# Reordering of VectorE, ScalarE and GpSimd work, and filler matmuls at the head, in an attention and mixture-of-experts kernel

### Which function is being tuned?

```python
x = x + attention(_layernorm(x), ctx, Wq, Wkv, null_kv, Wout, ln_scale, ln_bias)   # 4 x 256 tokens of 128; 16 heads of 64; one null key
x = x + experts(_layernorm(x), router_w, router_b, w1, b1, w2, b2, ln_w, ln_b)

# attention: softmax(q k^T / 8) over 256 context keys and the null key, times v, times Wout, then a layernorm
# experts (8, each 128 -> 512 -> 128, the two best of each token count):
logits = flat @ router_w.T + router_b
topk_vals, topk_idx = jax.lax.top_k(logits, 2)
topk_w = jax.nn.softmax(topk_vals, axis=-1)
for e in range(8):
    cw = jnp.sum(jnp.where(topk_idx == e, topk_w, 0.0), axis=-1)
    y = jax.nn.gelu(flat @ w1[e].T + b1[e], approximate=False)
    out = out + (y @ w2[e].T + b2[e]) * cw[:, None]
out = _layernorm(out + hidden_states, ln_w, ln_b)
```

### Which lines change?

In `split_lo` of GpSimd, weight piece 3 goes from pass p = 3 of the last batch to p = 4, and piece 8 from p = 7 to behind the power that follows the batch. `gap(1)` goes ahead of the additions on `x_sb`. The copy of `NW` (the null value's product) goes from VectorE to ScalarE. ScalarE runs each gelu ahead of the high-part copy of the quarter before. VectorE runs `experts_input(2)` ahead of `gated(4)`, `input_transposed(1)` behind `gated(5)` instead of ahead of `gated(6)`, and `gates(1)` right behind `largest(1)`. TensorE gets nine filler matmuls on `Ob` in the head.

```diff
--- before.py
+++ after.py
@@ -384,7 +384,7 @@
                     if last and p in (3, 5):
                         tail_power(0, (p - 3) // 2)
                     if last:
-                        split_lo(*{1: (0,), 2: (1, 2), 3: (3,), 4: (), 5: (4,), 6: (5, 6, 7), 7: (8,)}[p])
+                        split_lo(*{1: (0,), 2: (1, 2), 3: (), 4: (3,), 5: (4,), 6: (5, 6, 7), 7: ()}[p])
                 if not last:
                     scale(b + 1, 2)
 
@@ -394,17 +394,17 @@
 
             gap(0)
             tail_power(1, 0)
-            split_lo(9)
+            split_lo(8, 9)
             tail_power(1, 1)
             split_lo(10, 11)
             tail_power(2, 0)
             tail_power(2, 1)
+            gap(1)
             pool.wait_ge(x1_ok, len(GROUPS))
             pool.wait_ge(xn2_ok, len(GROUPS))
             for t in range(0, TILES, 2):
                 last = pool.tensor_tensor(x_sb[:, t:t + 2, :], x1[:, t:t + 2, :], l2b[:, None, :].to_broadcast([P, 2, DIM]), ALU.add)
             last.then_inc(xb_ok, 1)
-            gap(1)
             for n, (ts, _) in enumerate(ENDS):
                 power(ts, NORMS + 2 * len(GROUPS) + n + 1)
 
@@ -493,6 +493,8 @@
             qk_part(0, 4, lead_banks[4])
             qk_part(0, 5, lead_banks[5])
             wv_part(1)
+            act.wait_ge(nw_mm, 1)
+            act.activation(NW[:, :], Rb[0:HEADS, 0:DIM], ACT.Copy).then_inc(nw_sb, 1)
             exps(0, 1, 1)
             qk_part(0, 6, lead_banks[6])
             xnT_part(1)
@@ -580,15 +582,23 @@
 
             def gelus(u):
 
-                for f in range(FC):
+                def gelu(f):
                     act.wait_ge(w1_done, FC * u + f + 1)
                     if u:
                         act.wait_ge(h_lo, FC * (u - 1) + f + 1)
                     act.activation(Hf[:, f, :], Hb[f], ACT.Gelu, bias=b1_sb[:, place(u)[0] * FC + f:place(u)[0] * FC + f + 1]).then_inc(gelu_done, 1)
+
+                def high(f):
                     if f == 0 and u > 1:
                         act.wait_ge(w2_done, u - 1)
                     act.wait_ge(gelu_done, FC * u + f + 1)
                     act.activation(Hs[:, 0, (u % 2) * FC + f, :], Hf[:, f, :], ACT.Copy).then_inc(h_hi, 1)
+
+                gelu(0)
+                for f in range(1, FC):
+                    gelu(f)
+                    high(f - 1)
+                high(FC - 1)
 
             for u in range(UNITS_E):
                 gelus(u)
@@ -682,10 +692,10 @@
                                     [[xnT[:, r, t * P:(t + 1) * P] for r in range(2)]], [[NK_s[:, r, :] for r in range(2)]])
                 last.then_inc(ns_mm, 1)
 
-            def keep_busy(n):
+            def keep_busy(n, bank=Rb):
 
                 for _ in range(n):
-                    pe.matmul(Rb[:, 0:P], ident[:, :], ident[:, :], start=True, stop=True)
+                    pe.matmul(bank[:, 0:P], ident[:, :], ident[:, :], start=True, stop=True)
 
 
             pe.wait_ge(ident_ok, 2)
@@ -698,9 +708,12 @@
             pe.wait_ge(wk_lo, 1)
             for c in range(2):
                 qk(0, c, lead_banks[c])
+            keep_busy(2, Ob)
             scores(0, 0, 0)
+            keep_busy(3, Ob)
             pe.wait_ge(nk_lo, 1)
             null_keys(range(QT))
+            keep_busy(4, Ob)
             pe.wait_ge(wq_lo, 2)
             pe.wait_ge(wk_lo, 2)
             qk(0, 2, lead_banks[2])
@@ -1073,8 +1086,6 @@
             maxima((0, 1), (0, 0))
             qk_part(0, 4, lead_banks[4])
             qk_part(0, 5, lead_banks[5])
-            dve.wait_ge(nw_mm, 1)
-            dve.tensor_copy(NW[:, :], Rb[0:HEADS, 0:DIM]).then_inc(nw_sb, 1)
             qk_part(0, 6, lead_banks[6])
             xnT_part(1)
             qk_part(0, 7, lead_banks[7])
@@ -1283,12 +1294,10 @@
             input_statistics(1)
             for u in range(UNITS_E - 1):
                 hidden(u + 1)
-                if u == 6:
-                    input_transposed(1, Rb)
-                elif u == 7:
-                    gates(1)
-                elif u == 8:
+                if u == 8:
                     gates_transposed(1)
+                if u == 4:
+                    experts_input(2)
                 gated(u)
                 if u == 0:
                     experts_input(1)
@@ -1301,12 +1310,13 @@
                     input_statistics(2)
                     split_lo(13)
                 elif u == 4:
-                    experts_input(2)
                     split_lo(14)
                 elif u == 5:
+                    input_transposed(1, Rb)
                     split_lo(15)
                 elif u == 6:
                     largest(1)
+                    gates(1)
                 elif u == 9:
                     sum_statistics(0)
                 elif u == 10:
```

### Where does the old version spend its time?

The page is one execution under the profiler, slowest core; times in us unless marked ns, Lnnn a source line. Parts: engine busy times, 40 slices in busy tenths (PEclk is TensorE's granted clock), DMA queues, the critical chain, the costliest instruction groups (busy, mean ns, idle before and its releaser), DMA issues.

```text
span 312.7 us, 5956 instructions
## 1 busy us (share of the span) xinstructions
PE 287.2 (92%) x1940; PEld 230.3 (74%) x1940; DVE 227.9 (73%) x581; ACT 223.3 (71%) x573; POOL 122.2 (39%) x215
## 2 busy tenths in 40 slices
PE   5877999999999999999999985999998979999991
PEld 5776887787787788787887763777886767877870
DVE  2798487877467775578583578786889876299886
ACT  3665577877577785678784788689999755868960
POOL 2696377524235424235422767927102610010001
PEclk9798999999999999999999999999999979999997
DMA  7910600000000000000000022422212100221220
GB/s 210 398 40 1 199 6 2 0 2 0 2 0 0 0 0 0 0 0 0 0 0 2 0 69 67 134 71 74 62 36 60 40 0 2 67 69 36 69 67 34
DMA packets 7763, 14.23 MB, mean 46 GB/s; under 512 B 944, under 2 KB 1968, under 8 KB 7744
## 3 DMA queue, kind: packets, MB, share of 16 engines
q1 hardware_dynamic: 7456, 13.67, 13.7%
q10 hardware_dynamic: 288, 0.32, 0.3%
HBM read 13.43 MB, written 0.56 MB: 45 GB/s over the span
## 4 chain that ended last, share of the span: by engine, by line
PE 63%; DVE 15%; ACT 11%; issue 6%; POOL 1%; DMA 1%; SPq 1%; DVEq 0%; ACTq 0%; POOLq 0%
PE Rb L613 20%; PE Ob L666 9%; PE Tb L653 8%; PE S L613 7%; PE S L641 7%; ACT V L587 6%; PE Tb L883 5%; DVE QK L946 4%; PE Tb L613 2%; DMA V<-in_wq 1%; ACT big L532 1%; DVE xn L961 1%; ACT QK L591 1%; ACT Pr L457 1%; DVE xn L968 1%
## 5 line engine op out<-in xcount | busy, mean ns | idle before, releaser
L314 POOL TENSOR_SCALAR Pr<-Pr,rden 128x256 f32<-128x256 f32 x128 | 59.2, 483 | 91.2 <-DVE rden L1045 91.2
L457 ACT ACTIVATE Pr<-S,nm 128x256 f32<-128x256 f32 x128 | 58.8, 480 | 0.0
L946 DVE TENSOR_TENSOR QK<-V,QK 128x512 fp32r<-128x512 f32 x64 | 41.9, 687 | 12.7 <-ACT QK L591 12.6
L587 ACT ACTIVATE V<-S,cols_sb 128x512 f32<-128x512 f32 x64 | 43.1, 674 | 10.8 <-PE S L613 8.0
L613 PE MATMUL S<-xn2T,big 128*128 128x512 f32 x192 | 48.3, 400 | 0.2 <-ACT V L587 0.2
L883 PE MATMUL Tb<-QK,big 128*128 128x512 f32 x180 | 44.2, 395 | 0.1
L613 PEld LDWEIGHTS S<-xn2T,big 128*128 128x128 f32 x192 | 36.3, 192 | 8.5 <-ACT V L587 1.0
L591 ACT ACTIVATE QK<-V 128x512 fp32r<-128x512 f32 x64 | 40.5, 632 | 2.9
L1033 DVE TENSOR_REDUCE mx<-S 128x4 f32<-128x1024 f32 x32 | 39.1, 1222 | 2.2 <-PE S L641 0.8
L883 PEld LDWEIGHTS Tb<-QK,big 128*128 128x128 f32 x180 | 33.8, 190 | 8.1 <-issue 0.9
L360 POOL TENSOR_TENSOR rstd<-ve,mhalf 128x2 f32<-128x2 f32 (+1 forms) x9 | 8.3, 927 | 75.2 <-DVE ve L956 75.2
(11 more groups left out here) (164 smaller groups left out, 419.0 us busy)
## 6 DMA issues: line engine op xcount, KB each, us to landing
Wraw<-in_w_t SPq DMA_DIRECT2D x16, 256.0 KB, 3.0
Pr<-cw_scratch SPq DMA_DIRECT2D x16, 256.0 KB, 3.3
Wraw<-in_wv SPq DMA_DIRECT2D x2, 512.0 KB, 8.8
PT<-in_wk SPq DMA_DIRECT2D x1, 768.0 KB, 7.1
acc<-in_wout SPq DMA_DIRECT2D x1, 512.0 KB, 10.1
V<-in_wq SPq DMA_DIRECT2D x1, 384.0 KB, 5.3
x_sb<-in_x SPq DMA_DIRECT2D x1, 384.0 KB, 7.5
yT<-in_ctx_t SPq DMA_DIRECT2D x1, 384.0 KB, 8.0
```

The lines of the kernel that those rows point to most:

```text
L314: last = pool.tensor_scalar(Pr[:, p % 2, h, q, :], Pr[:, p % 2, h, q, :], rden[:, p % 4, h * QT + q:h * QT + q + 1], 1.0, ALU.mult, ALU.mult)
L457: last = act.activation(Pr[:, p % 2, h, q, :], S[:, p % 2, h, q * M:(q + 1) * M], ACT.Exp, bias=nm[:, p % 4, i:i + 1], scale=SCALE, accum_ ...
L587: act.activation(Hf[:, f, :], Hb[f], ACT.Gelu, bias=b1_sb[:, place(u)[0] * FC + f:place(u)[0] * FC + f + 1]).then_inc(gelu_done, 1)
L946: return dve.tensor_tensor(dst, full, hi.bitcast(F32), ALU.subtract)
```

### What were the times without the change?

| | before |
|---|---|
| median of 3 runs | 313.47 us (312.57 to 313.83) |
| profiled execution, its own time | 314.64 us |
| its span in the profile | 312.7 us |
| TensorE busy | 287.2 us (92%) |
| VectorE busy | 227.9 us (73%) |
| ScalarE busy | 223.3 us (71%) |
| GpSimd busy | 122.2 us (39%) |
| TensorE's share of the chain that ended last | 63% (VectorE 15%, ScalarE 11%) |
| mean of a gelu on ScalarE (L587), of a high-part copy (L591) | 674 ns, 632 ns |
| granted TensorE clock, mean | 0.978 |

### Faster or slower?

Run time went down by 3.0%.

| | before | after |
|---|---|---|
| median of four runs each | 313.65 us (312.57 to 315.50) | 304.31 us (303.29 to 305.64) |
| ratio | | 0.9699, 95% interval 0.9637 to 0.9761 |
| profiled execution, its own time | 314.64 us | 303.29 us |
| its span | 312.7 us | 301.4 us |
| granted TensorE clock, mean of the profiled execution | 0.978 | 0.995 |

The kernel is 9.3 us faster in the medians.

What follows compares the result with a forecast made beforehand. TensorE was taken to bound the kernel nearly everywhere, with the change acting on its holes. The terms 1.4 + 0.7 + 3.75 + 1.4 + 0.6 = 7.85 us came off 313.5 us, giving 305.6 us, range 303.0 to 309.3 us.

Steps and rivals of the forecast that it cites:

- Three waits of TensorE: Experts' phase: waits of 1.29, 1.89 and 0.57 us for the second chunk's input, low half and gates go, 3.75 us.
- slow up: Experts' phase, behind the stall before the router: an up of 4.32 us instead of 2.88 us, about 1.4 us back.
- Gelu ahead of copy: ScalarE's dependent pair taken apart; TensorE waits for it only in the last down, 0.62 us; counted as 0.6 us.
- The head: TensorE's 2.30 us wait for VectorE's copy of NW: 1.6 us less 0.2 us for nine fillers, 1.4 us.
- the last batch: Small VectorE operation takes 0.77 us during GpSimd's split of weight piece 3; splitting one pass later returns about 0.7 us.
- The danger that was named: Experts' phase: down waits one gelu, about 0.67 us, in all 16 units; 10.7 us lost, about 316 us; held unlikely.

### Why was the prediction right in the sum and wrong in three of its terms?

The prediction was 305.6 us (303.0 to 309.3 us); measured were 304.31 us, against 313.65 us before. The main cause of the measured gain is the order of VectorE's program in the experts' phase: with that order alone in the kernel before, it took 305.76 us instead of 313.32 us, a ratio of 0.9776 (0.9719 to 0.9833), and the stretch from the experts' first up (the product that fills a unit's hidden layer) to the end went from 108.61 to 102.78 us. The second cause is gelu ahead of copy: alone 309.76 us, and with both and nothing else 305.00 us. The range held the result, but not for the reasons given in each step: a term that was too small made up for two that were too large.

1. Three waits of TensorE for the second chunk's input, low half and gates, 1.29, 1.89 and 0.57 us, with 1.4 us more for a slow up behind the second, were to go: 5.15 us, since each piece came out of VectorE's program "a gated step or more earlier". After the change the three stretches that hold them are 1.45, 2.12 and 2.10 us shorter, 5.67 us. The term was right: VectorE runs its program in order, and the pieces stood behind work that nobody was waiting for. Its reading of the diff was not: only the input moved ahead of a gated step; the low half and the gates each moved ahead of one `hidden`, the four low parts of a unit, and that was enough. The slow up was the clock: before, the granted clock was 0.79 between 252 and 260 us, right behind the wait of 1.89 us, and the up took 4.32 us. With gelu ahead of copy alone the wait there was 1.43 us, the clock of the same stretch stayed at 1.00 and the up took 3.01 us; with no wait it took 3.03 us.

2. Gelu ahead of copy was to give 0.6 us, at the last down (the product behind the hidden layer) alone, because TensorE hardly waited for that pair inside the phase. This term was mis-sized: the change gives 0.79 us up to the seventh up, 0.44 us between the second chunk's gates and the last down, and 1.30 us from the last down to the last transposes, 2.53 us in all; the run with gelu ahead of copy alone has 0.79, 0.49 and 1.30 us in these places. The 0.79 us lie in the second and third ups, which took 3.06 and 3.25 us from start to start and then 2.82 and 2.72 us; in the third TensorE had waited 0.24 us for a gelu. ScalarE's timeline shows why. Before the change, the wait in the third up, and then ScalarE in the last unit:

```profile
215.46 0.96 PE L613 MATMUL S<-xn2T,big 128*128 128x512 f32 x3 [0.24 <-ACT V L587]
...
297.14 0.67 ACT L587 ACTIVATE V<-S,cols_sb 128x512 f32<-128x512 f32 x1
...
297.90 0.63 ACT L591 ACTIVATE QK<-V 128x512 fp32r<-128x512 f32 x1
...
298.44 0.68 ACT L587 ACTIVATE V<-S,cols_sb 128x512 f32<-128x512 f32 x1
```

After the change, in the last unit, with TensorE's last down behind it:

```profile
288.03 0.68 ACT L589 ACTIVATE V<-S,cols_sb 128x512 f32<-128x512 f32 x1
...
288.61 0.63 ACT L595 ACTIVATE QK<-V 128x512 fp32r<-128x512 f32 x1
289.12 0.69 ACT L589 ACTIVATE V<-S,cols_sb 128x512 f32<-128x512 f32 x1
...
289.69 1.16 ACT L595 ACTIVATE QK<-V 128x512 fp32r<-128x512 f32 x2
...
290.81 3.27 PE L916 MATMUL Tb<-QK,big 128*128 128x256 f32 x24
```

A copy started 0.76 us (0.71 us in the next pair) behind the gelu it depends on, and from gelu to gelu it took 1.30 us. After, a copy stands between two gelus that it has nothing to do with, and from gelu to gelu it takes 1.09 us. ScalarE was close to TensorE's pace: 19.32 us busy of 20 us between 220 and 240 us before. The prediction looked for TensorE's waits on the pair, found one, and did not ask what a quicker ScalarE does for VectorE. With gelu ahead of copy alone, VectorE got to the second chunk's input 2.16 us behind the seventh up instead of 3.53 us, early enough for TensorE not to wait for it at all, though its place in the program was the old one.

3. For the same reason the two orders do not add: 5.83 us and 4.89 us behind the experts' first up would be 10.7 us, and together they give 8.58 us. The first wait and the slow up can be taken away by either.

4. The head was to give 1.4 us: 1.6 us of TensorE's wait of 2.30 us for VectorE's copy of NW (the null value's product), less 0.2 us for the fillers. That step failed as it was reasoned. With the copy moved to ScalarE alone the kernel took 313.22 us beside 313.32 us, a ratio of 0.9985 (0.9945 to 1.0024); the interval would still hold 1.4 us, so the traces have to decide. In them TensorE's wait for NW turned into waits for VectorE's low halves (0.56 us) and ahead of the values (0.77 us). What the head waits for is VectorE: from its maxima to the end of the low half ahead of the first values it takes 5.47 or 5.48 us, with the copy and without it. The values start 0.43 to 0.44 us behind that low half with the copy on VectorE (two traces in which the clock stayed at 1.00) and 0.10 to 0.11 us with it on ScalarE. At one clock the copy is worth 0.3 to 0.4 us.

The 1.9 us that the two profiles show between the first scores and the first values (19.67 and 17.78 us) are mostly clock: before, it was 0.57 between 29 and 33 us, right behind the wait of 2.30 us, and the values started 7.44 us behind the maxima instead of 5.91 to 5.92 us. The change may take that away too, which the prediction did not price and no run settles. Of the four traces with the copy on VectorE the clock fell in two (to 0.57 and 0.61 behind waits of 2.30 and 2.02 us, 1.3 to 1.5 us lost) and stayed at 1.00 in two (behind 1.78 and 1.79 us); of the four with the copy on ScalarE it fell in none. The ten runs with the copy moved alone do not show such a gain: their mean clocks were 0.966 to 0.983, those of the thirteen runs of the kernel before 0.966 to 0.984.

The fillers give nothing that can be measured: without them the changed kernel took 303.68 us.

5. In the last batch 0.7 us was to come back by moving the split of weight piece 3 away from a small VectorE operation that took 0.77 us. That operation did get short, and the transposes behind it started 1.61 us behind TensorE's last work instead of 2.45 us. But the split now stands beside the residual addition, which took 2.41 us instead of 1.48 us, and TensorE's next product of probabilities and values waited 0.94 us for VectorE. By the timeline after:

```profile
185.57 2.41 DVE L1108 SCALAR_TENSOR_TENSOR xn<-xn,rstd,x_sb 128x128 f32<-128x128 f32 x4
...
186.34 1.49 POOL L352 TENSOR_TENSOR big<-Wraw,big 128x256 fp32r<-128x256 f32 x2
...
186.43 1.09 PE L663 MATMUL Tb<-ident,Pr 128*128 128x128 f32 x8 [1.61 <-POOL Pr L314]
...
188.46 0.87 PE L676 MATMUL Ob<-PT,V 128*64 128x256 f32 x6 [0.94 <-DVE O L959]
```

And with GpSimd's program as before (in the run with VectorE's order alone):

```profile
183.68 1.42 POOL L352 TENSOR_TENSOR big<-Wraw,big 128x256 fp32r<-128x256 f32 x2
...
184.35 0.77 DVE L1041 SCALAR_TENSOR_TENSOR nm<-mx,nsn 128x4 f32<-128x4 f32 x1
...
186.48 1.48 DVE L1097 SCALAR_TENSOR_TENSOR xn<-xn,rstd,x_sb 128x128 f32<-128x128 f32 x4
...
187.35 1.09 PE L653 MATMUL Tb<-ident,Pr 128*128 128x128 f32 x8 [2.46 <-POOL Pr L314]
...
188.44 1.08 PE L666 MATMUL Ob<-PT,V 128*64 128x256 f32 x8
```

That product starts at 188.46 us in the one and 188.44 us in the other, and the experts' first up at 200.96 and 201.02 us, with the first values of the head at 30.37 and 30.39 us: the term is zero. The move of piece 8 was not tried by itself. The Trainium skill, SBUF — State Buffer, section "SBUF: two separate sides", says that VectorE and GpSimd share one port pair as a lock, so that an operation of VectorE with two inputs in SBUF and a GpSimd operation that reads SBUF wait for one another in full. The trace agrees: a VectorE operation that takes 0.16 us elsewhere took 0.77 us beside GpSimd's split, and the four of the residual addition took 2.41 us instead of 1.48 us. By that rule the split costs VectorE something wherever VectorE has such operations, and moving it only pays where VectorE has time.

6. GpSimd's power for the gates, moved ahead of its additions, had no term in the sum, and rightly: with it behind the additions again the changed kernel took 304.29 us. The danger that was named, down waiting a gelu longer for the first high half in each unit (316 us), did not come: down follows an up of 2.88 us, and after the change no down of the phase shows idle time ahead of it.

The terms as measured are 5.67 + 2.53 + 0.4 + 0 = 8.6 us, where 7.85 us were forecast; the gelu term made up for the head and the last batch. The medians differ by 9.3 us. The 0.7 us between is not assigned to a cause: the changed kernel's runs had mean granted clocks of 0.985 to 0.995, those of the kernel before 0.966 to 0.984. Item 4 names one way in which the change itself may keep the clock higher ahead of the experts' phase; how much of the 0.7 us that is stays open.

### What carries over to other kernels?

In a program that runs in order, a piece that another engine waits for should stand at the first place where its inputs are there; read the place from the wait that ends last in that pass, then check that the piece, not its engine's whole pace, is late. A wait that is taken away counts only if what comes behind it was ready: follow the next two inputs before pricing it. And on an engine near the pace of the bottleneck, put an independent operation between a producer and its consumer, since the time saved reaches every engine that waits for it.

### What did the runs show of the hardware?

- A pair of dependent ScalarE operations over 128x512 elements costs 1.24 to 1.30 us from gelu to gelu, the same two interleaved with a neighbour 1.09 us: the copy starts 0.71 to 0.76 us behind the gelu it depends on, but 0.57 to 0.58 us behind one it does not depend on.
- Small VectorE operations of 0.16 to 0.19 us took 0.44 to 0.77 us beside GpSimd's additions or subtractions over 128x256 elements; without GpSimd's work in the same place they took 0.16 to 0.19 us again.
- The same program was granted different clocks: thirteen runs of the kernel before had means from 0.966 (315.68 us) to 0.984 (311.55 us). In the head a clock of 0.85 instead of 1.00 between 10 and 20 us cost nothing from the first scores to the first values (17.77 and 17.78 us).
- TensorE's granted clock fell right behind some of its idle stretches and not behind others: to 0.57 and 0.61 between 29 and 33 us behind 2.30 and 2.02 us, to 0.79 between 252 and 260 us behind 1.89 us in the kernel before and in the one with the copy of NW moved alone, while it stayed at 1.00 behind 1.78, 1.79 and 1.43 us.
